# Dot-product blocks without gaps, z packed in 44 DMAs a tile, and a seventh table by one-hot products

**Trace summary.** How to read it: one execution, slowest core, us unless ns; L and a number is a source line. 1 busy time by engine, 2 the same in 40 slices (tenths; PEclk the granted TensorE clock), 3 DMA queues, 4 the chain that set the end, 5 groups by cost and what they waited for, 6 DMA issues and landing times.

```text
span 437.6 us, 11157 instructions
## 1 busy us (share of the span) xinstructions
PE 378.8 (87%) x4450; PEld 372.6 (85%) x4450; DVE 229.6 (52%) x572; ACT 178.5 (41%) x322; POOL 311.1 (71%) x331
## 2 busy tenths in 40 slices
PE   0076889989989898989899898989899898988597
PEld 0065888989989898989899898989899898988596
DVE  5566534765463727465564727374655636344052
ACT  3453341444353444344452534354443434346051
POOL 5877777777777777777777777777777777777210
PEclk9998899999999999999999999999999999999889
DMA  7994221323323232323223142323223231222100
GB/s 191 284 275 102 76 72 51 93 67 81 80 53 108 53 101 56 101 59 91 66 54 106 49 107 53 98 59 98 62 73 84 54 106 49 71 57 66 31 10 10
DMA packets 29510, 36.74 MB, mean 84 GB/s; under 512 B 8983, under 2 KB 21589, under 8 KB 29364
## 3 DMA queue, kind: packets, MB, share of 16 engines
q0 software_dynamic: 10368, 21.03, 18.4%
q1 hardware_dynamic: 17108, 9.95, 9.2%
q10 hardware_dynamic: 2016, 5.51, 4.0%
HBM read 33.37 MB, written 0.01 MB: 76 GB/s over the span
## 4 chain that ended last, share of the span: by engine, by line
PE 40%; POOL 38%; issue 16%; DMA 2%; DVE 2%; ACT 0%; POOLq 0%; DVEq 0%
POOL rows L314 38%; PE tp L634 16%; PE gp L664 12%; PE h1p L676 4%; PE tp L645 3%; DMA rows<-in_tbl,idx 2%; PE h2p L686 2%; PE h1p L674 1%; DVE feats L344 1%; PE gp L785 1%; DVE onehot L383 0%; ACT feats L515 0%; DVE w1z L390 0%; PE gp L776 0%; PE h1p L686 0%
## 5 line engine op out<-in xcount | busy, mean ns | idle before, releaser
L314 POOL DMA_INDIRECT rows<-in_tbl,idx x320 | 308.0, 963 | 99.3 <-issue 96.0
L664 PE MATMUL gp<-feats 128*123 128x104 f32 x1024 | 122.9, 278 | 21.2 <-ACT feats L515 8.6
L634 PE MATMUL tp<-onehot,table_part 125*128 125x128 bf16 x2304 | 135.0, 222 | 7.0 <-issue 6.1
L634 PEld LDWEIGHTS tp<-onehot,table_part 125*128 125x128 bf16 x2304 | 133.6, 100 | 7.8 <-issue 7.8
L664 PEld LDWEIGHTS gp<-feats 128*123 128x123 f32 x1024 | 118.0, 194 | 24.3 <-issue 24.3
L515 ACT ACTIVATE dots<-gp 27x208 f32<-27x208 f32 x128 | 79.3, 620 | 86.9 <-PE gp L664 86.2
L515 ACT ACTIVATE feats<-tp 128x256 f32<-128x256 f32 (+2 forms) x87 | 56.5, 722 | 141.8 <-PE tp L634 75.1
L344 DVE COPY feats<-tp 128x256 f32<-128x256 f32 (+2 forms) x89 | 54.8, 671 | 113.2 <-PE tp L634 69.5
L335 DVE COPY dots<-gp 27x208 f32<-27x208 f32 x128 | 77.3, 604 | 62.1 <-PE gp L664 61.2
L645 PE MATMUL tp<-ident,rows 128*128 128x128 f32 x320 | 49.3, 277 | 26.4 <-DMA rows<-in_tbl,idx 24.3
L383 DVE TENSOR_SCALAR onehot<-hot_ids,row_of 125x384 bf16<-125x384 f16 x256 | 66.0, 321 | 4.7 <-ACT hot_ids L515 4.7
(11 more groups left out here) (35 smaller groups left out, 65.1 us busy)
## 6 DMA issues: line engine op xcount, KB each, us to landing
hot_ids<-in_hot_ids ACTq DMA_DIRECT2D x14, 384.0 KB
rows<-in_tbl,idx POOLq DMA_INDIRECT x320
dots<-in_tbl SPq DMA_DIRECT2D x6, 448.0 KB
dense<-in_dense_by_tile SPq DMA_DIRECT2D x1, 1024.0 KB, 12.7
hot_ids<-in_hot_ids SPq DMA_DIRECT2D x2, 384.0 KB
z<-dots SPq DMA_DIRECT2D x16, 39.0 KB
w<-in_W_top SPq DMA_DIRECT2D x1, 512.0 KB
z<-dots SPq DMA_DIRECT2D x16, 30.0 KB
```

The source lines that it names most:

```text
L314: pool.indirect_dma_start(rows[u][:, row_at[f] * D:(row_at[f] + 1) * D], None, io[f"tbl_{f - 1}"][:, :], bass.IndirectOffsetOnAxis(idx[u][ ...
L634: last = pe.matmul(tp[b][:, s * P:(s + 1) * P], part[:, rows_at:rows_at + D], onehot[g][:, hots:hots + P], start=c == 0 and i == 0, stop=c ...
L664: last = pe.matmul(gp[h % 2][0:P - PAD + NF, c * P:c * P + PER * (NF - 1)], feats[u][:, b * PAD:(b + PER - 1) * PAD + NF], batch[:, b:b + ...
```

**Starting point.**

| | us |
|---|---|
| time, median of 3 (range) | 439.98 (439.36 to 441.4) |
| the profiled execution: its own time | 439.46 |
| its span | 437.6 |
| PE (TensorE matmuls) busy | 378.8 (87%) |
| GpSimd (POOL) busy | 311.1 (71%) |
| VectorE (DVE) busy | 229.6 (52%) |
| ScalarE (ACT) busy | 178.5 (41%) |
| mean granted TensorE clock | 0.984 |
| PE busy in the 60 us from 240 to 300 | 55.98 |
| PE busy in the 60 us from 300 to 360 | 57.27 |
| chain that ended last: gathers of GpSimd | 38% of the span |
| chain that ended last: PE | 40% of the span |

**Task.**

```python
def _L0_rec_ref(dense_features, sparse_values):
    sd = jnp.einsum('bfd,bd->bf', sparse_values, dense_features)
    ss = jnp.einsum('bfd,bgd->bfg', sparse_values, sparse_values)
    iu, ju = jnp.triu_indices(F, k=1)
    pairs = ss[:, iu, ju]
    return jnp.concatenate([dense_features, sd, pairs], axis=1)
e = jnp.stack([tbl_0[ids[:, 0]], tbl_1[ids[:, 1]], ...], axis=1)
z = _L0_rec_ref(r_dense_features, e)
h = jnp.concatenate([z, r_dense_features], axis=1)
h = jnp.maximum(h @ W_top1 + b_top1, 0.0)   # W_top1 607 x 512
h = jnp.maximum(h @ W_top2 + b_top2, 0.0)   # W_top2 512 x 256
y = h @ W_top3                              # W_top3 256 x 1
```

**Modification.** A sample group of four now lies in feats as 27 features x 4 samples without unused columns, so that one matmul takes columns 4 to 107 against columns 0 to 103 and gives a 104 x 104 block. One engine copies the whole 104 x (8 x 104) half of gp into dots: VectorE the even halves, ScalarE the odd ones. In dots the four samples of a group now lie in different partitions, and a row of z of 128 samples is put together from four runs of 32 samples: each of the 11 packing DMAs becomes four, each with the same rows and a quarter of the bytes. In the last tile the 44 DMAs are dealt to the SP, ScalarE and GpSimd queues (18, 18 and 8). Feature 24 becomes hot: 7 features by one-hot products, 19 gathered. One layer-1 chunk is moved behind a later transpose. The order of samples within a tile changes, and the ids are loaded to match.

```diff
-HOT_GROUPS = ((22, 23, 25), (9, 15, 18))
-COLD_GROUPS = ((1, 2, 3, 4), (5, 6, 7, 8), (10, 11, 12, 13), (14, 19, 20, 21), (16, 17, 24, 26))
+HOT_GROUPS = ((22, 23, 24, 25), (9, 15, 18))
+COLD_GROUPS = ((1, 2, 3, 4), (5, 6, 7, 8), (10, 11, 12, 13), (14, 19, 20, 21), (16, 17, 26))
...
-    PAD = 32
-    PER = P // PAD
+    PER = 4
+    EVERY = P // PER
...
-    LAYER1_AFTER = (0, 1, 2, 3)
+    LAYER1_AFTER = (0, 1, 2, 4)
...
-    BY_POOL = 4
+    LAST_QUEUES = ("sp", "act", "sp", "act", "pool")
...
-        feats = [sb(f"feats{u}", [P, P * PAD]) for u in range(2)]
+        feats = [sb(f"feats{u}", [P, P * NF]) for u in range(2)]
...
-        def pack_piece(eng, u, piece, done):
+        def pack_piece(eng, u, piece, j, done):
+
             f, width, g, n, c, row = piece
-            eng.dma_start(z[u][row:row + n * width, c * P:(c + 1) * P], dots[u][g:g + n, f * P:(f + width) * P]) \
-               .then_inc(done, 16)
+            at = (g - 1) * PER + j
+            src = dots[u][at:at + (n - 1) * PER + 1:PER, f * P:(f + width) * P].rearrange("g (f b) -> g f b", b=P)
+            eng.dma_start(z[u][row:row + n * width, c * P + j * EVERY:c * P + (j + 1) * EVERY],
+                          src[:, :, j * EVERY:(j + 1) * EVERY]).then_inc(done, 16)
...
             def pack(u, k, t):
 
-                sp.wait_ge(gram_copied_dve, HALVES * (t + 1) + 2)
-                sp.wait_ge(gram_copied_act, HALVES * (t + 1) + 2)
-                for piece in pieces if there(t + 1) else pieces[:-BY_POOL]:
-                    pack_piece(sp, u, piece, packed[u] if there(t + 1) else last_packed[piece[4]])
+                if not there(t + 1):
+                    pack_last(sp, "sp")
+                    return
+                sp.wait_ge(gram_copied_dve, HALVES // 2 * (t + 1))
+                sp.wait_ge(gram_copied_act, HALVES // 2 * (t + 1))
+                for piece, j in itertools.product(pieces, range(PER)):
+                    pack_piece(sp, u, piece, j, packed[u])
...
-        def copy_gram(copy, u, h, js):
-
-            dst = dots[u][:, :].rearrange("g (f c j) -> g c f j", f=NF - 1, j=PER)
-            src = gp[h % 2][:, :].rearrange("p (c n) -> p c n", c=HALF)
-            for j in js:
-                last = copy(dst[0:NF, h * HALF:(h + 1) * HALF, :, j],
-                            src[j * PAD:j * PAD + NF, :, j * (NF - 1):(j + 1) * (NF - 1)])
-            return last
+        def copy_gram(copy, u, h):
+
+            src = gp[h % 2][0:OUT, :].rearrange("p (c n) -> p c n", c=HALF)[:, :, 0:OUT]
+            dst = dots[u][0:OUT, :].rearrange("p (n c) -> p c n", c=EVERY)
+            return copy(dst[:, h * HALF:(h + 1) * HALF], src)
...
-                batch = feats[u][:, :].rearrange("d (b f) -> d b f", f=PAD)
                 for c in range(HALF):
-                    b = (h * HALF + c) * PER
-                    last = pe.matmul(gp[h % 2][0:P - PAD + NF, c * P:c * P + PER * (NF - 1)],
-                                     feats[u][:, b * PAD:(b + PER - 1) * PAD + NF], batch[:, b:b + PER, 0:NF - 1],
-                                     start=True, stop=True)
+                    at = (h * HALF + c) * PER * NF
+                    last = pe.matmul(gp[h % 2][0:OUT, c * P:c * P + OUT], feats[u][:, at + PER:at + PER * NF],
+                                     feats[u][:, at:at + OUT], start=True, stop=True)
```

More of the change, by code:

```diff
@@ L1 @@
 from contextlib import ExitStack
+import itertools
 import numpy as np
@@ L104, in build @@
     assert ZC == -(-PAIRS // P)
-    LAYER1_AFTER = (0, 1, 2, 3)
+    LAYER1_AFTER = (0, 1, 2, 4)
     LAYER1_AFTER_LAST = (0, 1, 2, 2)
-    BY_POOL = 4
+    LAST_QUEUES = ("sp", "act", "sp", "act", "pool")
     HALF = 8
-    HALVES = P // PER // HALF
+    HALVES = EVERY // HALF
+    OUT = PER * (NF - 1)
     def progressions(fs):
@@ L190, in build @@
         last_packed = [sem(f"last_packed{c}") for c in range(ZC)]
-        packed_by_pool = sem("packed_by_pool")
+        packed_by_pool = [sem(f"packed_by_pool{c}") for c in range(ZC)]
         h1_ready = sem("h1_ready")
@@ L252, in build @@
             room[home] = tensor, left - n
+        last_moves = {queue: [] for queue in LAST_QUEUES}
+        for i, (piece, j) in enumerate(itertools.product(pieces, range(PER))):
+            last_moves[LAST_QUEUES[i % len(LAST_QUEUES)]].append((piece, j))
         def last_h1p(c):
@@ L263, in load_hot_ids, with pack_last @@
                .then_inc(hot_ids_loaded[u], 16)
-        def pack_piece(eng, u, piece, done):
+        def pack_piece(eng, u, piece, j, done):
             f, width, g, n, c, row = piece
-            eng.dma_start(z[u][row:row + n * width, c * P:(c + 1) * P], dots[u][g:g + n, f * P:(f + width) * P]) \
-               .then_inc(done, 16)
+            at = (g - 1) * PER + j
+            src = dots[u][at:at + (n - 1) * PER + 1:PER, f * P:(f + width) * P].rearrange("g (f b) -> g f b", b=P)
+            eng.dma_start(z[u][row:row + n * width, c * P + j * EVERY:c * P + (j + 1) * EVERY],
+                          src[:, :, j * EVERY:(j + 1) * EVERY]).then_inc(done, 16)
+        def pack_last(eng, queue):
+            eng.wait_ge(gram_copied_dve, HALVES // 2 * TILES)
+            eng.wait_ge(gram_copied_act, HALVES // 2 * TILES)
+            for piece, j in last_moves[queue]:
+                pack_piece(eng, 1, piece, j, (packed_by_pool if queue == "pool" else last_packed)[piece[4]])
         @block.sync
         def _(sp):
-            ids_by_tile = io["ids"].rearrange("(p t) f -> p (t f)", p=P)
-            sp.dma_start(ids[:, :2 * FIELDS], ids_by_tile[:, :2 * FIELDS]).then_inc(first_ids_loaded, 16)
+            ids_by_tile = io["ids"].rearrange("(j c t) f -> c j (t f)", j=PER, c=EVERY)
+            sp.dma_start(ids[:, :2 * FIELDS], ids_by_tile[:, :, :2 * FIELDS]).then_inc(first_ids_loaded, 16)
             for u in range(2):
@@ L284, in _ @@
                 if s == 3:
-                    sp.dma_start(ids[:, 2 * FIELDS:], ids_by_tile[:, 2 * FIELDS:]).then_inc(ids_loaded, 16)
+                    sp.dma_start(ids[:, 2 * FIELDS:], ids_by_tile[:, :, 2 * FIELDS:]).then_inc(ids_loaded, 16)
                     sp.dma_start(dense[:, :], io["dense_by_tile"][:, :]).then_inc(dense_loaded, 16)
@@ L323, in _ @@
             over_tiles(pool, gather)
[L325 to L328, removed]
-        def copy_gram(copy, u, h, js):
-            dst = dots[u][:, :].rearrange("g (f c j) -> g c f j", f=NF - 1, j=PER)
-            src = gp[h % 2][:, :].rearrange("p (c n) -> p c n", c=HALF)
-            for j in js:
-                last = copy(dst[0:NF, h * HALF:(h + 1) * HALF, :, j],
-                            src[j * PAD:j * PAD + NF, :, j * (NF - 1):(j + 1) * (NF - 1)])
-            return last
+            pack_last(pool, "pool")
+        def copy_gram(copy, u, h):
+            src = gp[h % 2][0:OUT, :].rearrange("p (c n) -> p c n", c=HALF)[:, :, 0:OUT]
+            dst = dots[u][0:OUT, :].rearrange("p (n c) -> p c n", c=EVERY)
+            return copy(dst[:, h * HALF:(h + 1) * HALF], src)
         def copy_features(copy, u, b, fs):
-            src = tp[b][:, :].rearrange("d (f b) -> d f b", b=P)
-            dst = feats[u][:, :].rearrange("d (b f) -> d f b", f=PAD)
+            src = tp[b][:, :].rearrange("d (f c j) -> d f c j", c=EVERY, j=PER)
+            dst = feats[u][:, :].rearrange("d (c f j) -> d f c j", f=NF, j=PER)
             for at, f, n, step in progressions(fs):
-                last = copy(dst[:, f:f + (n - 1) * step + 1:step, :], src[:, at:at + n, :])
+                last = copy(dst[:, f:f + (n - 1) * step + 1:step], src[:, at:at + n])
             return last
@@ L387, in make_onehot @@
                     made.then_inc(onehot_ready[g], 1)
-            dve.sem_inc(gram_copied_dve, 2)
             dve.memset(w1z[:, :], 0.0).then_inc(w1z_zeroed, 1)
@@ L393, in _ @@
                 stage_rows(u, u)
-            for u in range(2):
-                dve.memset(feats[u][:, :].rearrange("d (b f) -> d b f", f=PAD)[:, :, NF:], 0.0).then_inc(setup_done, 1)
             dve.memset(ones[:, :], 1.0).then_inc(setup_done, 1)
@@ L399, in _ @@
             copy(row_of32[:, :], row_of[:, :]).then_inc(setup_done, 1)
-            dve.wait_ge(setup_done, 4)
+            dve.wait_ge(setup_done, 2)
             for g in range(NH):
@@ L425, in copy_grams @@
             def copy_grams(u, t, after):
-                for h in range(HALVES):
+                for h in range(0, HALVES, 2):
                     dve.wait_ge(gram_ready, HALVES * t + h + 1)
-                    copy_gram(copy, u, h, (0, 1)).then_inc(gram_copied_dve, 1)
+                    copy_gram(copy, u, h).then_inc(gram_copied_dve, 1)
                     after(h)
+                    after(h + 1)
             def split_step(s):
@@ L510, in _ @@
         def _(act):
-            act.sem_inc(gram_copied_act, 2)
-            act.wait_ge(setup_done, 4)
+            act.wait_ge(setup_done, 2)
             def copy(dst, src):
@@ L536, in place_dense @@
```

(39 more changed lines are left out.)

**Estimate beforehand.** The SP queue was taken to bound the kernel: packing from 58 us, 15 x 44 x 0.775 = 511 us, last tile 14 us, layers 4 us, giving 587 us. The stated forecast was 580 us, range 505 to 612 us.

**After the run.** The kernel now needs 39.1% more time.

| | before | after |
|---|---|---|
| time, median us (range) | 439.89 (439.36 to 441.4), 4 runs | 611.0 (610.13 to 616.13), 4 runs |
| ratio, 95% interval | | 1.391 (1.382 to 1.399) |
| span of the profiled execution, us | 437.6 | 609.0 |
| PE busy, us | 378.8 | 420.6 |
| mean granted TensorE clock | 0.984 | 0.868 |

The account below looks back on a forecast made before the run.

Parts of the forecast that it names:

- The number of DMAs decides, not their bytes: SP queue: a packing DMA keeps it 0.775 us in the median, hardly depending on size; a quarter of the bytes saves little.
- the prediction's strongest way to another outcome: SP queue: 128-byte-run DMAs issue under 0.5 us, queue under 22 us a tile, kernel 428 us; chance of faster 0.12.
- 44 DMAs need more of the queue than a tile lasts, and every tile must pass it: SP queue in each tile: 44 packing DMAs cost 27 us at the lowest, 34 at the median, more than any engine needs.
- The sum: Whole kernel: packing start 58 us, 15 tiles 511 us, last tile's DMAs 14 us, layers 4 us, together 587 us.
- the price of one DMA: SP queue: each packing DMA was charged the median of 0.775 us, over 15 x 44 DMAs.
- The layers behind the last packing: End of the kernel: the layers after the last tile's packing were to take 4 us.
- 18 DMAs of the last tile on this queue, 14 us: Last tile, SP queue: its 18 packing DMAs were to add 14 us after the 15 tiles.
- PE would wait and its clock fall: PE: it would sit waiting for z, and its clock may fall; no size given.
- The rest of the change would be worth 5 to 15 us: Whole kernel without the SP queue's limit: tiles of 24 to 24.5 us, kernel 425 to 435 us.
- the gathers set the pace, at 25 us a tile: GpSimd in a steady tile: 20 gathers of 1.26 us, about 25 us, carry the chain; 19 need about 24 us.
- The dot-product matmuls may lose a little of their time with 104 weight columns: PE: dot-product matmuls, 0.12 us each before, may get a little shorter with 104 weight columns instead of 123.
- The large copies at perhaps 0.9 us: VectorE and ScalarE: copies into dots fall from eight of 0.6 us each to two, perhaps 0.9 us, holding nothing up.

**Why the prediction was right, and by how much its terms were off.**

The main cause, shown: the SP queue is kept about 0.8 us by each DMA that packs dots into z, the same whether it carries a whole piece or a quarter. With 44 of them a tile the queue needs 35.1 us a tile, where the other engines need about 24.5 us, and it sets the pace of the kernel. Packing with 11 DMAs in the otherwise unchanged new kernel gave 439.4 us instead of 611.0 us; packing with 44 in the otherwise unchanged old kernel gave 618.8 us instead of 439.9 us.

**The number of DMAs decides, not their bytes: right.** It was read from two facts of the old trace, that 11 packing DMAs kept the queue 8.76 us and that 32 weight DMAs, many of one or a few rows, kept it 0.76 us each. That the latter went on at this rate with the DMA engines idle was read too strongly: these were a third busy from 40 to 50 us and a quarter from 50 to 53 us. In the new trace 678 DMAs of a quarter of the size took 541.5 us, 0.799 us each, none under 0.577 us, so the prediction's strongest way to another outcome, DMAs that issue in under 0.5 us, was closed. Even DMAs of a single run of 128 bytes, three put behind each whole packing DMA, took 0.589 us each and brought that kernel from 439 to 537 us. That shows a price of about 0.6 us for each DMA instruction; what the rest, some 0.2 us, goes by is open. The Trainium skill, "Perfetto Trace Analysis", section "What "DMA-bound" means", tells a kernel bound by the DMA sequencer from one bound by the DMA engines: the issuing engine's track is solid with DMA slices, and these are descriptor generation, not data movement. The new trace agrees: a solid queue of 541.5 us beside a row of DMA engines whose digit is 3 or less from the fourth of 40 slices on. The same section advises large descriptors against it. Here the whole 512-byte runs in 11 DMAs cost 0.79 us a DMA and the 128-byte runs in 44 cost 0.80 us, so the size of the runs did not show, and what helped was the smaller number of DMAs. No full DMA engine stood behind the queue: from 588.5 to 599 us, with little but packing to move, the packets of all engines laid over each other cover 1.6 of the 10.5 us.

**44 DMAs need more of the queue than a tile lasts, and every tile must pass it: right.** Layer 1 reads z two tiles later, which hides how late one packing comes. It cannot hide a queue that takes longer than a tile for every tile, as the lag grows from tile to tile. With 33 DMAs a tile, 26.8 us, the kernel took 481.0 us; with 11, 8.7 us, nothing of the queue was seen in the time.

**The sum: right in its form, its terms too small.** It gave 587 us; the number forecast was 580 us, and nothing in the prediction says why it is 7 us lower. 611.0 us was measured, 1 us inside the top of the range, and that it fell inside is luck. The step that was mis-sized most is the price of one DMA, taken as the median, 0.775 us, where a queue adds up means and the short pauses between two DMAs. The mean was there to be read, 8.76 / 11 = 0.796 us; it came out at 0.799 us, and 15 x 44 x 0.024 us are 16 us. The layers behind the last packing were put at 4 us. In the new trace the last packing DMA ends at 599.9 us and the span at 609.0 us, 9.1 us: 1.6 us of landing, three layers, and the output. In the old trace this end could be read at 8.1 us, from 429.5 to 437.6 us. The execution's own time, 610.8 us, is 1.8 us above the span, which was left out as well.

**18 DMAs of the last tile on this queue, 14 us: right, 14.4 us.** The ScalarE and GpSimd queues took their shares from 572 us on and were done with them at 588 and 578 us. The SP queue was still packing the tile before, until 585.5 us, and then worked through its own 18 until 599.9 us. So the 26 DMAs given away spared it some 21 us (an estimate, 26 x 0.80 us), and more of them on ScalarE's and GpSimd's might have spared it more; that was not run. SP's price did not rise beside the others: 0.78 us a DMA, 0.83 us on ScalarE's queue (17 in 14.03 us), 0.56 us on GpSimd's (5 in 2.82 us).

**PE would wait and its clock fall: right, and nearly without effect on the time.** PE waited 142 us in all for z. In the stretch from 306 to 311 us, just after 10.1 us without a matmul, the granted clock was 0.50, the level of 1.2 GHz, and it was 0.97 in the next 4 us. PE's busy time was 420.6 us against 387.1 us in the kernel with 11 DMAs, so 33 us went to the low clock, most of it in time that PE would otherwise have waited. Only behind the last packing does it count: from 602 to 604.5 us the granted clock was 0.50 again, and that end took 1 us longer than before. The Trainium skill, "TensorE: Matmul & The Clock Gate", section "What's actually happening", says that an idle engine drops to 1.2 GHz and comes back to 2.4 GHz after sustained work; the trace agrees.

**The rest of the change would be worth 5 to 15 us: wrong.** With only the number of packing DMAs put back, the new kernel took 439.4 us, ratio 0.998 (0.995 to 1.001) to the kernel before. The step that failed is that the gathers set the pace, at 25 us a tile, so that one gather less shortens every tile. In the kernel before, PE's tiles already followed each other at 24.3 us (first dot-product matmul of the fourth tile at 122.0 us, of the fifteenth at 389.0 us). The gathers, back to back, had a lead that they used up only at the end. After the first 30 us PE waited for gathered rows once, in the last tile:

```profile
410.50 0.66 PE L645 MATMUL tp<-ident,rows 128*128 128x128 f32 x4 [3.44 <-DMA rows<-in_tbl,idx]
```

and its clock fell there: the granted clock was 0.68 from 410 to 415 us and 0.63 from 415 to 420 us. With 19 gathers and 11 packing DMAs the last gather started at 396.8 us instead of 408.0 us, this wait and this low clock were gone, and from the fifteenth tile's dot products on the kernel needed 7.7 us less. But those began 7.6 us later: the fourth tile's came at 128.6 us instead of 122.0 us, and PE's tiles took 24.4 us. Why the start is later was not tried; one more table is loaded and split there, and packing began at 58.5 us instead of 55.6 us. PE was busy 58.1 of 60 us from 300 to 360 us in that kernel, 57.3 us before. By groups of matmuls over the kernel, the seventh table added 26.2 us of one-hot products, the dot products gave back 17.6 us, and the transposes 3.7 us; these overlap in time and do not add up to the change of PE's busy time, which rose by 8.3 us, from 378.8 to 387.1 us. About 10 us of each tile are one-hot products.

The prediction's own terms held a warning: 23.5 us of PE, 1.8 more and 0.15 less, are over 25 us, unless the dot products give back what was called a little. That PE bounds both kernels' tiles is read from the traces; a kernel with the new blocks and only six tables, which would have shown what the blocks alone bring, was not run.

**The dot-product matmuls may lose a little of their time with 104 weight columns: right.** The matmul with 104 weight columns took 3.09 / 32 = 0.097 us, that with 123 took 3.58 / 32 = 0.112 us, both over 104 moving columns and both at the high clock; that is 1 us a tile. **The large copies at perhaps 0.9 us: wrong; that they hold nothing up: nearly right.** They took 1.61 us on VectorE and 1.61 to 1.62 us on ScalarE for 104 x 832 values; with 11 packing DMAs PE waited 0.7 us in all for them, and its weight loads 3.8 us.

**What to carry to other kernels.**

Count the DMAs that pass one queue in a steady stage and multiply by the mean time that one keeps the queue; if that exceeds the stage, slack of a tile does not hide it, as here with quarter-size transfers and DMA engines a tenth to three tenths busy. A layout that makes matmuls and copies cheaper has to be paid where the data is put together again: here it saved about 1 us of matmul a tile and multiplied the number of packing DMAs by four. And when one of two engines that run level is relieved by giving work to the other, look first at how often the other really waits for it (here once, 3.4 us), and work out the new total of the other.

**What the runs showed of the hardware.**

- A DMA of one 128-byte run kept the SP queue 0.589 us in the median and never less than 0.512 us; one of 39 KB in 78 runs was 0.852 us in the one tile looked at before the change. The price went with the piece and not with its bytes: over 15 tiles the piece of 39 KB had a median of 0.85 us whole and 0.81 to 0.90 us in quarters, that of 24 KB 0.61 and 0.59 us, and that of 3 KB 0.68 and 0.62 to 0.70 us. Two loads over all 128 partitions were cheaper than any of these, 0.35 us for w1a and 0.43 us for w1b with 11 packing DMAs, though w1a had taken 2.18 us in the kernel before.
- The pace of a short fp32 matmul fell with its weight columns. At 104 moving columns, 123 against 104 weight columns made 0.112 against 0.097 us, a ratio of 0.86, where the columns have 0.85. The Trainium skill, "TensorE: Matmul & The Clock Gate", section "LDWEIGHTS (loading the stationary operand)", says that a weight load takes time by its columns, P / 1.2 ns; an estimate from that page is 16 ns for 19 columns less, and the trace has 15 ns. The moving columns also lie without gaps since the change, so the weight columns were not varied by themselves.
- The copies from PSUM into feats became much faster with the new layout: 128 x 512 values took 1.06 us on VectorE and 1.08 us on ScalarE when every value was written 128 bytes from the last one, and 0.69 and 0.60 us when four neighbours were written together. By form, of the kernel before and then of the kernel with 11 DMAs:

```profile
L515 ACT ACTIVATE feats<-tp 128x512 f32<-128x512 f32 x25 | 27.0, 1079 | 31.5 <-PE tp L645 20.1 <-issue 11.1
...
L344 DVE COPY feats<-tp 128x512 f32<-128x512 f32 x23 | 24.4, 1060 | 29.2 <-PE tp L645 21.5 <-issue 7.7
```

```profile
L530 ACT ACTIVATE dots<-gp 104x832 f32<-104x832 f32 x32 | 51.8, 1619 | 97.7 <-PE gp L682 97.7
...
L362 DVE COPY feats<-tp 128x512 f32<-128x512 f32 x32 | 22.0, 688 | 76.4 <-PE tp L663 32.6 <-PE tp L652 31.7 <-issue 12.1
L530 ACT ACTIVATE feats<-tp 128x512 f32<-128x512 f32 x32 | 19.2, 599 | 64.1 <-PE tp L663 29.4 <-PE tp L652 28.7 <-issue 5.6
```

  The copies into dots, which still write single values 128 bytes apart, took 1.94 ns a value, and the old feats copies 2.07 to 2.11 ns; the new feats copies took 1.17 to 1.34 ns. The Trainium skill, "SBUF — State Buffer", section "Door 1: The DMA port swizzle", says that SBUF has lines of 16 bytes and that each access that crosses to a new line pays a penalty. The three layouts agree with that, but the stride was not varied by itself.
